# Four graph layers on one core: the softmax layer's first running sum moved to TensorE, with a new order of the stores

### What is the reference?

```python
h = max(layernorm(x), 0)                      # 6,250 nodes x 16
# second layer, 206,250 edges sorted by target node:
w_m = (edge_attr_16 @ W_msg + b_msg).reshape(E, 16, 16)
w_a = (edge_attr_16 @ W_attn + b_attn).reshape(E, 16, 16)
e1, e2 = w_m * h[src][:, :, None], w_a * h[src][:, :, None]
seg_max = segment_max(e2, dst)
ex = exp(e2 - seg_max[dst])
attn = ex / segment_sum(ex, dst)[dst]
x = x + segment_sum(e1 * attn, dst).sum(axis=1)
# the other layers: two graph convolutions, a relational layer (90 types),
# an edge-conditioned layer, each on max(layernorm(x), 0), added to x
```

### What was edited?

For each block, the sum of the first edge's two rows and the scaled carry is no longer an addition of VectorE in SBUF but two products of TensorE with the identity, accumulated in one PSUM bank. The first product waits for the weighed messages of the first pair of edges, the second for the scaled carry. VectorE's sum of the second edge reads that bank and waits for it; ScalarE copies the bank back to SBUF, for the store. The maximum that stood between the first and the second sum now directly precedes the next maximum. In the stores, the maxima go first, ahead of the first halves of denominators and numerators, which also wait for ScalarE's copy. TensorE's first difference of a block waits for that copy as well, since it uses the same bank.

```diff
--- before.py
+++ after.py
@@ -488,10 +488,11 @@
 
             def store(b, s, done):
 
-                sp.wait_ge(S("soft_sum"), (B1 - 1) * b + B1 // 2)
+                sp.wait_ge(S("soft_sum"), (B1 - 2) * b + B1 // 2 - 1)
+                put(b, s, 0, 0, B1)
+                sp.wait_ge(S("soft_row"), b + 1)
                 put(b, s, 1, 0, B1 // 2)
                 put(b, s, 2, 0, B1 // 2)
-                put(b, s, 0, 0, B1)
                 sp.wait_ge(S("soft_done"), done)
                 put(b, s, 1, B1 // 2, B1 // 2)
                 put(b, s, 2, B1 // 2, B1 // 2)
@@ -769,10 +770,21 @@
                                          scale=GH[:, s, t, i:i + 1])
                 ins.then_inc(S("soft_ap"), 1)
 
+            def first_rows(b, s):
+
+                act.wait_ge(S("soft_first"), b + 1)
+                act.wait_ge(S("soft_sum"), (B1 - 2) * b + 1)
+                act.activation(XS[:, s, 1:3, 0, :], PS[0:P, 3072:3584].rearrange("p (a c) -> p a c", a=2),
+                               ACT.Copy).then_inc(S("soft_row"), 1)
+
             def soft(b, s, k, first, left):
                 if left >= 1:
-                    for t in range(AT + 1, B1):
-                        scaled(b + 1, (s + 1) % 3, k + (s == 2), t)
+                    scaled(b + 1, (s + 1) % 3, k + (s == 2), AT + 1)
+                    scaled(b + 1, (s + 1) % 3, k + (s == 2), AT + 2)
+                if not first or s >= 1:
+                    first_rows(b - 1, (s + 2) % 3)
+                if left >= 1:
+                    scaled(b + 1, (s + 1) % 3, k + (s == 2), AT + 3)
                 for n in range(6):
                     if n == 4 and left >= 2:
                         scaled(b + 2, (s + 2) % 3, k + (s >= 1), AT)
@@ -796,6 +808,7 @@
                     soft(3 * k + s, s, k, False, 2)
             for s in range(3):
                 soft(NB1 - 3 + s, s, THIRD - 1, False, 2 - s)
+            first_rows(NB1 - 1, 2)
             act.wait_ge(S("cd"), 2)
             act.activation(FT[:, :, :], FT[:, :, :], ACT.Exp).then_inc(S("ce"), 1)
             act.wait_ge(S("hd"), 1)
@@ -1033,8 +1046,19 @@
                 pe.matmul(PS[0:P, (4 + n % 2) * 512:(5 + n % 2) * 512], XT[:, s, t * P:(t + 1) * P],
                           W6[:, :], start=True, stop=True).then_inc(S("soft_am"), 1)
 
+            def first_sum(b, s):
+
+                pe.wait_ge(S("soft_exp"), 6 * b + 5)
+                pe.wait_ge(S("soft_num"), 5 * b + 1)
+                bank = PS[0:P, 3072:3584].rearrange("p (a c) -> p a c", a=2)
+                pe.matmul(bank, ident[0:P, 0:P], XS[:, s, 1:3, 0, :], start=True, stop=False)
+                pe.wait_ge(S("soft_carry"), b + 1)
+                pe.matmul(bank, ident[0:P, 0:P], SC, start=False, stop=True).then_inc(S("soft_first"), 1)
+
             def soft(b, s, k, first, left):
                 ahead, k1 = (s + 1) % 3, k + (s == 2)
+                if not first or s >= 1:
+                    first_sum(b - 1, (s + 2) % 3)
                 if left >= 1:
                     for t in range(AT + 2, B1):
                         scalable(b + 1, ahead, k1, t)
@@ -1049,6 +1073,8 @@
                     pe.wait_ge(S("soft_max"), MAXES * b + min(B1 + 1 + 2 * n, MAXES))
                     if not first or 6 * s + n >= 2:
                         pe.wait_ge(S("soft_exp"), 6 * b + n - 1)
+                    if n == 0 and (not first or s >= 1):
+                        pe.wait_ge(S("soft_row"), b)
                     bank = PS[0:P, (6 + n % 2) * 512:(7 + n % 2) * 512]
                     if n < 5:
                         t = B1 - 2 - 2 * n
@@ -1075,6 +1101,7 @@
                     soft(3 * k + s, s, k, False, 2)
             for s in range(3):
                 soft(NB1 - 3 + s, s, THIRD - 1, False, 2 - s)
+            first_sum(NB1 - 1, 2)
             pe.wait_ge(S("soft_done"), NB1)
             for a in range(6):
                 ins = pe.transpose(PS[:, (a // 4) * 512 + (a % 4) * 128:(a // 4) * 512 + (a % 4) * 128 + P],
@@ -1652,17 +1679,16 @@
                 v.tensor_tensor(SC, XS[:, (s + 2) % 3, 1:3, B1 - 1, :], mid(DC, 2),
                                 ALU.mult).then_inc(S("soft_carry"), 1)
                 yield
-                for t in range(B1):
-                    to = XS[:, s, 1:3, t, :]
-                    if t == 0:
-                        dve.wait_ge(S("soft_num"), 5 * b + 1)
-                        dve.wait_ge(S("soft_carry"), b + 1)
-                        ins = v.tensor_tensor(to, to, SC, ALU.add)
+                for t in range(1, B1):
+                    to, last = XS[:, s, 1:3, t, :], XS[:, s, 1:3, t - 1, :]
+                    if t == 1:
+                        dve.wait_ge(S("soft_first"), b + 1)
+                        last = PS[0:P, 3072:3584].rearrange("p (a c) -> p a c", a=2)
                     else:
                         if t % 2 == 0:
                             dve.wait_ge(S("soft_num"), 5 * b + t // 2 + 1)
-                        dve.wait_ge(S("soft_sum"), (B1 - 1) * b + t)
-                        ins = v.scalar_tensor_tensor(to, XS[:, s, 1:3, t - 1, :], KR[:, s, t, 1:2], to, ALU.mult, ALU.add)
+                        dve.wait_ge(S("soft_sum"), (B1 - 2) * b + t - 1)
+                    ins = v.scalar_tensor_tensor(to, last, KR[:, s, t, 1:2], to, ALU.mult, ALU.add)
                     ins.then_inc(S("soft_sum") if t < B1 - 1 else S("soft_done"), 1)
                     yield
                     if t % 2 and t < B1 - 1:
@@ -1685,9 +1711,10 @@
                 product(b, s, 1, 1)
                 next(new)
                 product(b, s, 2, 0)
-                for _ in range(4):
+                for _ in range(3):
                     next(new)
                     next(old, None)
+                next(new)
                 next(new)
                 product(b, s, 2, 1)
                 next(old, None)
```

### What does the profiler show before the change?

One profiled execution on the slowest core, in us unless ns is written; L12 is line 12 of the kernel. 1 busy time (PEld: TensorE's weight loads), 2 busy tenths in 40 slices (PEclk: granted clock), 3 DMA queues, 4 the chain that ended last, 5 costly groups with the idle time before them and its releaser, 6 DMA issues.

```text
span 9956.6 us, 130666 instructions
## 1 busy us (share of the span) xinstructions
PE 7831.3 (79%) x35883; PEld 4255.5 (43%) x35883; DVE 7481.3 (75%) x13981; ACT 2854.9 (29%) x12169; POOL 7791.9 (78%) x5210
## 2 busy tenths in 40 slices
PE   0899995999974777777777777754999996899994
PEld 0566553555542333333333333322656554455552
DVE  2566552444536999999999999987888786688884
ACT  0111111000005666666666666643000000000000
POOL 5788886777767888888888888855888887688887
PEclk6999996999986777777777778776999997899997
DMA  1333331222224666666666666657232231333332
GB/s 31 100 109 98 104 98 39 66 67 64 63 45 112 188 197 192 197 185 196 191 198 190 198 192 197 192 169 219 76 81 78 71 80 41 98 107 99 98 98 53
DMA packets 491777, 1213.45 MB, mean 122 GB/s; under 512 B 237032, under 2 KB 274360, under 8 KB 470892
## 3 DMA queue, kind: packets, MB, share of 16 engines
q1 hardware_dynamic: 242522, 994.11, 30.8%
q0 software_dynamic: 213680, 110.92, 9.7%
q10 hardware_dynamic: 35440, 106.85, 3.3%
HBM read 417.99 MB, written 787.23 MB: 121 GB/s over the span
## 4 chain that ended last, share of the span: by engine, by line
POOL 38%; issue 25%; DVE 17%; PE 15%; DMA 2%; DVEq 1%; ACT 1%; SPq 1%; POOLq 0%; ACTq 0%
POOL arena L557 38%; PE PS L914 11%; DVE arena L1621 4%; DVE arena L1625 3%; DVE arena L1665 3%; PE PS L936 2%; DVE arena L1634 2%; DVE arena L1645 2%; DVE arena L1743 1%; PE PS L1056 1%; DVEq L1613 1%; PE PS L1057 1%; ACT arena L768 1%; DVE arena L1356 0%; DVE arena L1660 0%
## 5 line engine op out<-in xcount | busy, mean ns | idle before, releaser
L914 PE MATMUL PS<-arena,TB 125*128 125x500 bf16 (+1 forms) x18711 | 4043.2, 372 | 140.4 <-DVE arena L1324 94.2
L557 POOL DMA_INDIRECT arena<-d_feat,srci x1650 | 3021.6, 1831 | 550.1 <-issue 495.4
L914 PEld LDWEIGHTS PS<-arena,TB 125*128 125x128 bf16 x18711 | 1835.5, 100 | 2022.8 <-issue 193.7
L557 POOL DMA_INDIRECT arena<-d_h,srci x1518 | 1976.4, 1302 | 611.9 <-issue 452.3
L768 ACT ACTIVATE arena<-PS,arena 125x32 f32<-125x32 f32 x10560 | 1918.8, 480 | 56.8 <-DMA arena<-d_feat,srci 56.8
L1324 DVE TENSOR_SCALAR arena<-arena,lane 125x2000 bf16<-125x2000 f16 (+3 forms) x1848 | 1203.0, 709 | 367.2 <-PE PS L914 248.3
L557 POOL DMA_INDIRECT arena<-d_rel,irel x858 | 1208.3, 1408 | 306.9 <-issue 261.3
L1336 DVE SCALAR_TENSOR_TENSOR arena<-arena,lane,PS 128x500 f32<-128x500 f16 x891 | 631.0, 710 | 1006.0 <-PE PS L914 829.0
L557 POOL DMA_INDIRECT arena<-d_nn,srci x759 | 1073.1, 1414 | 283.4 <-issue 230.4
L1056 PE MATMUL PS<-arena,ident 125*125 125x512 f32 x1650 | 1085.3, 745 | 206.9 <-DVE arena L1625 206.6
L1665 DVE SCALAR_TENSOR_TENSOR arena<-arena 125x512 f32<-125x512 f32 x1485 | 1099.7, 741 | 0.3
(11 more groups left out here) (262 smaller groups left out, 6072.9 us busy)
## 6 DMA issues: line engine op xcount, KB each, us to landing
d_soft_den<-arena SPq DMA_DIRECT2D x330, 560.0 KB
d_soft_num<-arena SPq DMA_DIRECT2D x330, 560.0 KB
d_soft_max<-arena SPq DMA_DIRECT2D x165, 1120.0 KB
d_x<-arena ACTq DMA_DIRECT2D x165, 241.7 KB
arena<-d_x SPq DMA_DIRECT2D x165, 241.7 KB
d_rel<-arena SPq DMA_DIRECT2D x50, 669.4 KB
arena<-d_pick SPq DMA_DIRECT2D x33, 875.0 KB
arena<-d_lane SPq DMA_DIRECT2D x33, 875.0 KB
```

The costliest lines, as they stand in the source:

```text
L557: gp.indirect_dma_start(out=dst, out_offset=None, in_=table, in_offset=bass.IndirectOffsetOnAxis(ap=index, axis=0)).then_inc(S(sem), 16)
L914: ins = pe.matmul(PS[:, acc_at(L, q):acc_at(L, q) + w], TB[:, part, g * LANES * F:(g + 1) * LANES * F], OH[L][i][:, g, at:at + w], start=g ...
```

### How long did it take before?

| what | value |
|---|---|
| time, median of 3 | 9957.92 us (9952.09 to 9960.9) |
| the profiled execution's own time | 9958.45 us |
| its span in the profile | 9956.6 us |
| VectorE busy | 7481.3 us (75%) |
| TensorE busy | 7831.3 us (79%) |
| GpSimd busy | 7791.9 us (78%) |
| ScalarE busy | 2854.9 us (29%) |
| in the softmax layer, 4400 to 5200 us: VectorE busy | 786.59 of 800 us |
| the same stretch: TensorE, ScalarE busy | 581.98 us, 543.95 us |
| the same stretch: mean granted TensorE clock | 0.79 |

### Did it help?

The edit cost 0.91% of the run time.

The changed kernel takes 10047.85 us (median of 7, 10038.26 to 10055.49) against 9955.78 us (median of 8) for the kernel before: the ratio is 1.0091, 95% interval 1.008 to 1.0103. It is 92 us slower. The profiled execution has a span of 10048.3 us. In 4400 to 5200 us VectorE is now busy for 753.64 us of 800, where it was 786.60 us, and the granted TensorE clock is 0.85 instead of 0.79.

What follows compares the result with a forecast made beforehand. VectorE's own stream was taken as the bound: -0.60 + 0.9 + 0.1 = +0.4 us per block, times 165 blocks +66 us, less 16 us for TensorE's clock. Forecast 10008 us, range 9935 to 10080 us.

Steps and rivals of the forecast that it cites:

- VectorE sets the pace, and only its stream counts: In the softmax stage, about 21.7 us per block, VectorE sets the pace; its largest wait is only 0.35 us per block.
- The addition gives back 0.60 us per block: Removing VectorE's first addition saves 0.60 us per block, the time to the next start, though it takes 0.68 us.
- The exposed trip costs 0.9 us: VectorE idles 0.9 us per block before the second sum, from 4820.23 to near 4821.1, awaiting TensorE's second identity product.
- Two adjacent maxima that depend on each other cost an estimated 0.1 us: In VectorE's stream, two dependent maxima now stand side by side, adding an estimated 0.1 us per block.
- The fuller TensorE keeps its clock and gives back 16 us: The two products partly fill TensorE's gap, so its clock may hold longer; a quarter, 16 us, is taken off.
- ScalarE's copy and the stores fall into slack: ScalarE's new copy of the sum and the changed order of the stores were claimed to fall into slack.

### Why was the prediction right, and where it was off?

The kernel became 92 us slower, 10047.85 us for 9955.78 us. The main cause is a round trip that VectorE, the engine that sets the pace, waits out in each block. The addition that was taken off it had cost 0.60 us of its stream. In its place TensorE's second identity product can start only when VectorE's scaled carry is done, and VectorE's next sum needs that product. The sum therefore starts 1.90 us after the carry's start, where VectorE would have been free after 1.00 us: 0.90 us are lost, of which the trace shows 0.82 us as idle time, 68 times in 1,500 us, released by the second product. When the carry's product was left out and all else kept, the kernel took 9867.89 us, 83 us less than the kernel before. When the carry's product was kept and two maxima and a product were put ahead of the sum, it took 9861.89 us.

- **VectorE sets the pace, and only its stream counts.** Right. In six kernels the block's length is the sum of three parts of VectorE's stream, its stretch from the scaled carry to the second weighing, its wait ahead of the first weighing, and a rest of 17.64 to 17.68 us that is the same in all. Changes of the first two, times 165 blocks, give the measured differences within 7 us.
- **The addition gives back 0.60 us per block.** Right. Such an instruction takes 0.60 us from its start to the next one's, and in the kernel with two maxima and a product ahead of the sum, where nothing is waited for, the stretch from the carry to the second weighing is 3.26 us instead of 3.66: 0.60 us less for the addition, 0.20 us more for a pair of adjacent maxima, which that order has as well.
- **The exposed trip costs 0.9 us.** Right. It was foreseen that the sum would start 1.2 us after the carry's end, near the duration of one product at the full clock (1.02 us) and two hand-overs. It starts 1.22 us after it (4810.08 against 4808.86); that this meets the estimate so closely is in part luck, as the product took 1.12 us and not 1.02, and the two hand-overs 0.05 us each and not 0.1. The clock is full there in the changed kernel.
- **Two adjacent maxima that depend on each other cost an estimated 0.1 us.** The right mechanism, mis-sized. Start to start it is 0.60 us, where a maximum followed by another operation takes 0.40 us. With the product put between the two maxima the carry reached the second weighing after 3.95 us and not 4.17: 0.21 us per block, 35 us in all. The Trainium skill, page "VectorE: DVE Perf Modes", section "The DRAIN you can't avoid", reports a chain of copies in which a semaphore after each costs nothing extra. No run here has the same pair with and without a semaphore; what the trace shows is that a maximum that waits for the one just before it starts 0.20 us later than an independent neighbour does, and for this kernel that measurement decides.
- **The fuller TensorE keeps its clock and gives back 16 us.** Wrong: this step failed. The mean granted clock did rise between 4400 and 5200 us, from 0.79 to 0.85, but the wait ahead of the first weighing went from 0.33 to 0.37 us per block, a cost of 7 us. That wait ends with an exponential, which needs the differences "logit minus maximum" that TensorE forms in six steps. Between 3600 and 6400 us VectorE waited in exactly the blocks in which the identity products of the first two differences both ran wholly at the half clock (1.91 us or more each): 42 of 130 blocks before, 63 of 126 in the changed kernel. So what the higher mean brought fell elsewhere: the products for logits and messages, on which no wait of VectorE ended, took 470 ns instead of 564, and those of the differences 745 ns against 746. The same split holds in the other kernels: with two maxima and a product ahead of the sum 22 of 133 blocks waited, and with the maxima apart 55 of 128. With the carry's product left out it was 24 of 132; another 24 of its blocks, in which the second of these products began at the half clock and ended at the full one, waited 0.12 to 0.21 us. No run changed the clock alone. Nor was the wait all a matter of the clock to begin with: before, 9.7 of its 24.2 us in 1,500 us were two waits behind gathers that took 12.3 us each. Without these two VectorE's idle time there was 14.5 us before and 23.4 us after. The Trainium skill, page "TensorE: Matmul & The Clock Gate", section "Part 1: The HAM clock gate (the "warmup" mystery)", says that the gate follows how busy TensorE has been recently. The trace agrees: in one block of the changed kernel the clock fell at 4812.6 us, after TensorE had stood idle from 4810.8 to 4812.5 us, and rose at 4819.4 us, when it had been busy without a break since 4815.8 us.
- **ScalarE's copy and the stores fall into slack.** Right for the stores: their new order alone took 9947.61 us, a ratio of 0.9997 (0.9988 to 1.0007). The copy was not run by itself; with copy and stores both in place and the trip covered, the kernel is 0.9% faster than before, and the rest of VectorE's block is as long as before within 0.02 us, so they cost little. TensorE's first difference also waits for the copy, but in the changed kernel it never started less than 1.8 us after the copy's end.

The sum as it should have been: -0.60 + 0.90 + 0.21 + 0.04 = +0.55 us per block, 91 us. It had been put at +0.4 us and 16 us off, 50 us. The sign came from the round trip, and half of the missing 42 us (the 16 us and the 7 us) from taking credit for a clock that did not hold where it would have helped; the rest came mainly from the size of one dependent pair.

### What carries over to other kernels?

Work moved off the engine that sets the pace is not saved if that engine supplies the last input and needs the result: the trip there and back must be covered by independent instructions of its own, so count them before the move. Here 1.22 us from the end of the input to the use of the result had to be covered, one maximum was there (0.40 us from its start to the next), and two maxima and a product turned a loss of 92 us into a gain of 89 us. And a better mean clock is worth something only if it holds under the instructions whose end somebody waits for: look block by block at which of them ran at the half clock, since a mean over all blocks, as 745 and 746 ns here, hides it.

### What was not expected?

A maximum that depends on the maximum directly before it starts 0.12 us after that one's end (0.60 us from start to start with a duration of 0.48), while an independent instruction starts 0.08 us before that end. The trace shows the first as idle time, 8.4 us in 1,500 us, and the second as overlap.

The gathers of GpSimd became faster with no change to them, and the reason stays open. These are their rows after, and in the kernel with two maxima and a product ahead of the sum:

```profile
L558 POOL DMA_INDIRECT arena<-d_feat,srci x675 | 857.4, 1270 | 637.3 <-DVE arena L1661 452.0 <-issue 185.3
```

```profile
L558 POOL DMA_INDIRECT arena<-d_feat,srci x713 | 1162.0, 1630 | 341.0 <-issue 195.7 <-DVE arena L1661 145.3
```

They took 1862 ns before in the same 1,500 us, 1270 ns after, 1269 ns without the carry's product, 1707 ns with the two maxima apart and 1630 ns with two maxima and a product ahead of the sum; with the stores' order alone it was 1823 ns. The kernels with 1269 and 1630 ns lie within 6 us of each other, so this is not where the time went: GpSimd now waits for VectorE to free its rows, 452.0 us, instead of working longer. Three gathers of the kernel before took 12.3 us each between 3600 and 6400 us, and none in the other five traces took over 4 us; why is open as well.
